# Combining the expert outputs inside the next attention layer, and spreading a gate chain over the loop that follows

**Profile.** The page is one execution under the profiler, slowest core; times in us unless marked ns, Lnnn a source line. Parts: engine busy times, 40 slices in busy tenths (PEclk is TensorE's granted clock), DMA queues, the critical chain, the costliest instruction groups (busy, mean ns, idle before and its releaser), DMA issues. The chain is left out here.

```text
span 1307.0 us, 26004 instructions
## 1 busy us (share of the span) xinstructions
PE 1060.1 (81%) x9758; PEld 826.0 (63%) x9778; DVE 654.6 (50%) x1430; ACT 517.7 (40%) x1006; POOL 539.4 (41%) x650
## 2 busy tenths in 40 slices
PE   6889999999988752899991487834989996978897
PEld 4665666656655432899991365623878774767786
DVE  3346656655654531221114443335666676896665
ACT  1445555545544321233230131214555554553443
POOL 7766766766777732122214460021432316340000
PEclk8999999999989755899996698976999998999999
DMA  5567567577544427999972453255678875210000
GB/s 174 180 238 271 190 249 273 172 261 266 191 161 152 164 100 267 327 344 398 341 261 73 142 174 127 65 160 168 200 270 283 278 255 200 66 50 17 9 17 25
DMA packets 104698, 247.04 MB, mean 189 GB/s; under 512 B 16576, under 2 KB 54416, under 8 KB 98576
## 3 DMA queue, kind: packets, MB, share of 16 engines
q1 hardware_dynamic: 71488, 129.24, 28.6%
q0 software_dynamic: 33104, 116.33, 26.2%
HBM read 171.98 MB, written 73.53 MB: 188 GB/s over the span
## 5 line engine op out<-in xcount | busy, mean ns | idle before, releaser
L1075 POOL DMA_INDIRECT r_buf<-in_rpe,r_cur x288 | 279.9, 972 | 125.2 <-issue 69.7
L779 DVE TENSOR_REDUCE a_nm<-a_sc 128x4 f32<-128x1024 f32 (+2 forms) x106 | 121.7, 1148 | 127.5 <-PE a_sc L500 124.6
L645 ACT ACTIVATE a_pT<-a_tr 128x1024 f32<-128x1024 f32 (+1 forms) x106 | 102.3, 965 | 132.1 <-PE a_tr L502 132.1
L500 PE MATMUL a_sc<-a_km,a_qm 32*128 32x256 f32 (+2 forms) x968 | 120.2, 372 | 4.1 <-DVE a_nm L779 4.1
L502 PE MATMUL a_tr<-a_qm,a_km 32*128 32x256 f32 (+2 forms) x968 | 118.6, 369 | 2.9 <-ACT a_pT L645 2.9
L500 PEld LDWEIGHTS a_sc<-a_km,a_qm 32*128 32x128 f32 x968 | 77.8, 190 | 42.0 <-issue 35.0
L1290 ACT ACTIVATE e_h<-e_ph,e_b 128x128 f32<-128x128 f32 x184 | 52.6, 368 | 115.2 <-PE e_ph L1249 115.2
L1249 PEld LDWEIGHTS e_ph<-e_xsT,e_w 128*128 128x128 f32 x736 | 87.5, 195 | 2.8 <-DVE e_xsT L1304 1.7
L1249 PE MATMUL e_ph<-e_xsT,e_w 128*128 128x128 f32 x736 | 88.0, 279 | 1.0 <-DVE e_xsT L1304 1.0
L1260 PE MATMUL e_po<-e_w,e_h 128*128 128x256 f32 x368 | 85.7, 388 | 0.0
L2327 PE MATMUL x_banks<-x_ident,x_rows 128*128 128x128 f32 x576 | 75.7, 275 | 12.2 <-DMA x_rows<-pos_rows 9.4
(11 more groups left out here) (337 smaller groups left out, 2137.9 us busy)
## 6 DMA issues: line engine op xcount, KB each, us to landing
pos_rows<-r_buf POOLq DMA_DIRECT2D x72, 512.0 KB
x_rows<-pos_rows SPq DMA_DIRECT2D x72, 512.0 KB, 4.6
e_w<-in_w POOLq DMA_DIRECT2D x23, 1024.0 KB, 6.3
e_w<-in_w SPq DMA_DIRECT2D x23, 1024.0 KB, 8.4
xs_by_expert<-a_zeros SPq DMA_DIRECT2D x32, 608.0 KB
r_buf<-in_rpe,r_cur POOLq DMA_INDIRECT x288
work<-centred SPq DMA_DIRECT2D x8, 528.0 KB, 6.3
xq<-runmax SPq DMA_DIRECT2D x8, 512.0 KB, 6.4
```

Source lines behind the costliest of these rows:

```text
L500: last_s = pe.matmul(out, lhsT, rhs, start=(s[0] == L1), stop=True, skip_group_check=True)
L645: act.activation(pT[n % 4][:, :, 0:width], bank_of("t", at)[:, :, 0:width], ACT.Exp).then_inc(s_exp, 1)
L779: dve.tensor_reduce(dst, src, AX.X, ALU.max, negate=True).then_inc(s_max, 1)
L1075: pool.indirect_dma_start(out=self.buf[i][:, j, :], out_offset=None, in_=self.dram["rpe"], in_offset=bass.IndirectOffsetOnAxis(ap=self.cur ...
```

**Timings so far.**

| what | before |
|---|---|
| median of three runs | 1303.44 us (1302.92 to 1305.17) |
| the profiled execution's own time | 1308.55 us |
| its span in the trace | 1307.0 us |
| TensorE matmul busy | 1060.1 us (81%) |
| VectorE busy | 654.6 us (50%) |
| ScalarE busy | 517.7 us (40%) |
| GpSimd busy | 539.4 us (41%) |
| DMA, mean over the span | 189 GB/s |

**Reference program.**

```
x = _layernorm(x + _L0_ffn_ref(x, ...))      # top-1 experts; the sum and the norm are the "combination"
x = _layernorm(x + _L1_attn_ref(x, ...))     # q, k, v, rotary, softmax over 256 keys; result is x4
x = _layernorm(x + _L1_xattn_ref(x, ctx, ctx, ...))
x = _layernorm(x + _L1_ffn_ref(x, ...))

def _L1_xattn_ref(q, k, v, igate_w, ..., rpe, ..., hops):
    pos_emb = rpe[hops]                                       # table rows, 256 x 256 of them
    gate_in = concat([q, k, v]); ig = gate_in @ igate_w.T + igate_b; fg = gate_in @ fgate_w.T + fgate_b
    csum = cumsum(log_sigmoid(fg)); log_D = csum[s] - csum[t] + ig[t]  (lower triangle)
    max_log_D = max(log_D); D = exp(log_D - max_log_D)        # running maxima and decays
    k_hop = einsum('bhvc,vmhc->bhvm', q, pos_emb)             # the table loop
    C = (q k^T / sqrt(DH) + k_hop) * D
    h = C / (maximum(abs(sum(C)), exp(-max_log_D)) + EPS) @ v
    return layernorm_per_head(h) * (1 + ln_w) + ln_b
```

**Modification.**

`moe_combine`, `mlstm_gates`, `load_queries` and `query_block` are gone as blocks.

- Layer 1's GpSimd issues the sixteen gathers; VectorE sums and normalises four tiles ahead of pass 0 and four more within each pass, straight into the tile that layer 1 transposes. x3 is no longer written or read.
- The turned x4 is copied into the query tiles `xq`, which stay in SBUF; x4T is no longer written or read. The gate matmuls read `xq`, and the context is loaded once for all eight elements at the block's start and kept for the scores.
- GpSimd clears `qblk` after its table rows and fills it pass by pass; the last pass's part is shared by three engines at the end. The passes are unrolled.
- The gate chain runs inside the table loop at groups 2, 4, 5, 6 and 17 on VectorE, 3 and 7 on ScalarE and 16 on TensorE; the loads of the first two maxima move from the loop's load steps 6 and 7 to 16 and 17. The later schedule starts at group FIRST + 5 and has a stride of 11 groups (FIRST + 2 and 12 before; FIRST is 20).
- The loads of `lnw` and `lnb` go behind the first load of table rows.

```diff
-            moe_combine(nc, dram, x2, tile_pos[:], wtop[:])
-        layer1_attention(nc, dram, attention, rows.rest)
-        until_layer1.close()
...
-                mlstm_gates(nc, dram, aT, eT, lambda sp: load_queries(sp, dram, xqs, s_xq, ctx_tile, s_ctx), (store,))
-                query_block(nc, qblk, xqs[0], s_xq)
-                cross_attention_and_experts(nc, dram, centred, store, qblk, xqs, work, s_xq, s_ctx, aT, eT)
+            layer1_attention(nc, dram, attention, rows.rest, x2, tile_pos[:], wtop[:], xq, ctx_tile, store, qblk)
+        until_layer1.close()
+        cross_attention_and_experts(nc, dram, centred, store, qblk, xq, work, aT, eT)
...
 # layer1_attention, GpSimd
+            for i in range(TT):
+                pool.indirect_dma_start(
+                    out=x[:, i, :], out_offset=None, in_=dram["ys"],
+                    in_offset=bass.IndirectOffsetOnAxis(ap=tile_pos[:, i:i + 1], axis=0)).then_inc(s_got[i], 16)
             pool_share(pool)
+            pool.memset(store[:], 0.0).then_inc(s_cleared, 1)
+            pool.wait_ge(s_cleared, 1)
+            for t in range(PASSES - 1):
+                fill(pool, pool.tensor_copy, t, range(4))
+            fill(pool, pool.tensor_copy, PASSES - 1, (3,))
...
 # layer1_attention, VectorE
+            def sums(t):
+                for i in range(4 * t, 4 * t + 4):
+                    dve.wait_ge(s_got[i], 16)
+                    dve.scalar_tensor_tensor(x[:, i], x[:, i], wtop[:, i:i + 1], x2[:, i], ALU.mult, ALU.add)\
+                        .then_inc(s_sum, 1)
...
+            def norms(t):
+                dve.wait_ge(s_cmv, 4 * t + 4)
+                dve.wait_ge(s_crstd, t + 1)
+                for p in range(2):
+                    for i in range(4 * t + 2 * p, 4 * t + 2 * p + 2):
+                        ins = dve.tensor_scalar(x[:, i], x[:, i], cmv[:, i, 0:1], crstd[:, i:i + 1],
+                                                ALU.subtract, ALU.mult)
+                    ins.then_inc(s_x[p], 1)
...
 # layer1_attention, the loads and the turned x4
-            for p in range(2):
-                load_x(p, p)
-                load_c(p, p)
+            sp.dma_start(ctx_tile, dram["cT"].rearrange("b p k s -> p b k s")).then_inc(s_cT, 16)
...
-                act.copy(x4T[p][:], pm[p][:]).then_inc(s_copied[p], 1)
+                b = 2 * (t - 1) + p
+                act.copy(xq[:, :, b].rearrange("p v k s -> p k v s"),
+                         pm[p][:].rearrange("p k (v s) -> p k v s", v=QT)).then_inc(s_copied[p], 1)
...
 # cross_attention_and_experts
-            return FIRST + 2 + 12 * q
+            return FIRST + 5 + 11 * q
...
+            sp.wait_ge(s_qk, SLABS)
+            sp.dma_start(gf, dram["gate_f"].rearrange("b h s -> (b h) s")).then_inc(s_gates, 16)
+            sp.dma_start(gi, dram["gate_i"].rearrange("b h s -> (b h) s")).then_inc(s_gates, 16)
...
-                if at in (6, 7):
-                    load_max(at - 6)
+                if at == 8:
+                    sp.wait_ge(s_m, 1)
+                    sp.dma_start(dram["runmax"], m).then_inc(s_runmax, 16)
+                if at in (MAXIMA, MAXIMA + 1):
+                    load_max(at - MAXIMA)
...
+            GATE_ROWS = {2: 0, 4: 1, 5: 2, 6: 3, HALVES + 1: 4}
```

More of the change, by code:

```diff
@@ L1336, in _ @@
                 finish(FULL, i - REST[0])
[L1339 to L1412, removed]
@@ L1436, in layer1_attention @@
         eps = sb("eps", [P, 1])
-        x = two("x", [P, QT, D])
+        x = sb("x", [P, TT, D])
+        cst = sb("cst", [P, TT, 6])
+        cmv = sb("cmv", [P, TT, 2])
+        clnv = sb("clnv", [P, TT])
+        crstd = sb("crstd", [P, TT])
         xT = two("xT", [P, KT, S])
-        cT = two("cT", [P, KT, S])
         qT = two("qT", [P, KT, S])
@@ L1462, in layer1_attention @@
         s_x = sems("x")
-        s_cT = sems("cT")
+        s_got = [sem(f"got{i}") for i in range(TT)]
+        s_sum = sem("sum")
+        s_cst = sem("cst")
+        s_cmv = sem("cmv")
+        s_clnv = sem("clnv")
+        s_crstd = sem("crstd")
+        s_cT = sem("cT")
+        s_cleared = sem("cleared")
+        s_filled = sem("filled")
         s_step = sems("step")
@@ L1483, in layer1_attention, with turned_out, fill @@
         PASSES = B // 2
+        def turned_out(t):
+            return (t + 1) * STEPS1 + 6 if t + 1 < PASSES else PASSES * STEPS1 + 2
+        def fill(eng, copy, t, hps):
+            for p in range(2):
+                eng.wait_ge(s_copied[p], turned_out(t))
+            for hp in hps:
+                of = slice(32 * hp, 32 * hp + 32)
+                src = xq[of, 0, 2 * t:2 * t + 2].rearrange("p b k v -> p (k v) b")
+                dst = qblk[of].rearrange("p k v n -> p (k v) n")[:, :, 8 * hp + 2 * t:8 * hp + 2 * t + 2]
+                copy(dst, src).then_inc(s_filled, 1)
         @block.sync
         def _(sp):
[L1487 to L1493, removed]
             def store(t, p, tail):
@@ L1507, in store @@
                                  gates[p][8 * g:8 * g + 8, :]).then_inc(s_sent_g[p], 16)
-            for p in range(2):
-                load_x(p, p)
-                load_c(p, p)
+            sp.dma_start(ctx_tile, dram["cT"].rearrange("b p k s -> p b k s")).then_inc(s_cT, 16)
             with sp.Fori(0, PASSES - 1) as t:
                 for p in range(2):
-                    sp.wait_ge(s_x_read[p], t + 1)
-                    load_x(2 * t + 2 + p, p)
+                    store(t, p, (t + 1) * STEPS1 + 4)
                 for p in range(2):
[L1517 to L1520, removed]
+                    sp.wait_ge(s_sent[p], 16 * t + 16)
                     sp.wait_ge(s_sent_g[p], 32 * t + 32)
@@ L1540, in turn @@
                     for qt in range(QT):
-                        ins = pe.transpose(pm[p][:, k, qt * P:(qt + 1) * P], src[p][:, qt, k * P:(k + 1) * P], ident[:])
+                        ins = pe.transpose(pm[p][:, k, qt * P:(qt + 1) * P], src[:, qt, k * P:(k + 1) * P], ident[:])
                 ins.then_inc(s_step[p], 1)
@@ L1553, in turn_x4 @@
                 pe.wait_ge(s_x4[p], t)
-                turn(t, p, n, x4)
+                turn(t, p, n, x4[p])
             def gates_of(t, p, n):
                 free(t, p, n)
-                pe.wait_ge(s_cT[p], 16 * t)
+                b = 2 * (t - 1) + p
+                if b == 0:
+                    pe.wait_ge(s_cT, 16)
+                halves = pm[p][0:16, 0].rearrange("p (v s) -> p v s", v=QT)
                 for k in range(KT):
-                    pe.matmul(pm[p][0:16, 0], gw[:, k, :], x4T[p][:, k, :], start=(k == 0), stop=False)
+                    pe.matmul(halves, gw[:, k, :], xq[:, :, b, k, :], start=(k == 0), stop=False)
                 for k in range(KT):
-                    ins = pe.matmul(pm[p][0:16, 0], gwc[:, k, :], cT[p][:, k, :], start=False, stop=(k == KT - 1))
+                    ins = pe.matmul(pm[p][0:16, 0], gwc[:, k, :], ctx_tile[:, b, k, :], start=False, stop=(k == KT - 1))
                 ins.then_inc(s_step[p], 1)
@@ L1609, in one_pass @@
                     ins.then_inc(s_pv[p], 1)
-            one_pass(0, True)
-            with pe.Fori(1, PASSES) as t:
-                one_pass(t, False)
+            for t in range(PASSES):
+                one_pass(t, t == 0)
             for p in range(2):
@@ L1627, in root, with combined_roots @@
                 act.activation(rstd[p][:], lnv[p][:], ACT.Exp, scale=-0.5).then_inc(s_rstd[p], 1)
+            def combined_roots(t):
+                own = slice(4 * t, 4 * t + 4)
+                act.wait_ge(s_cmv, 4 * t + 4)
+                act.activation(clnv[:, own], cmv[:, own, 1], ACT.Ln, bias=eps[:]).then_inc(s_clnv, 1)
+                act.wait_ge(s_clnv, t + 1)
+                act.activation(crstd[:, own], clnv[:, own], ACT.Exp, scale=-0.5).then_inc(s_crstd, 1)
             def x4_turned(t, p, n):
@@ L1662, in one_pass @@
                         gates_of(t, p, 5)
-            one_pass(0, True)
-            with act.Fori(1, PASSES) as t:
-                one_pass(t, False)
+            act.wait_ge(s_w, 1)
+            combined_roots(0)
+            for t in range(PASSES):
+                one_pass(t, t == 0)
             for p in range(2):
@@ L1672, in _ @@
                 gates_of(PASSES, p, 1)
+            act.wait_ge(s_cleared, 1)
+            fill(act, act.copy, PASSES - 1, (2,))
         @block.vector
@@ L1692, in _ @@
             dve.wait_ge(s_w, 6)
+            def sums(t):
[3 more added lines that the diff above has]
+                        .then_inc(s_sum, 1)
+                for i in range(4 * t, 4 * t + 4):
+                    dve.wait_ge(s_sum, i + 1)
+                    dve.bn_stats(cst[:, i], x[:, i]).then_inc(s_cst, 1)
+                for i in range(4 * t, 4 * t + 4):
+                    dve.wait_ge(s_cst, i + 1)
+                    dve.bn_aggr(cmv[:, i], cst[:, i]).then_inc(s_cmv, 1)
+            def norms(t):
+                dve.wait_ge(s_cmv, 4 * t + 4)
```

(211 more changed lines are left out.)

39 lines of the change are left out of this document (19 added, 20 removed).

**Predicted.** The prediction took the kernel around the change to be bound by hand-overs between stages, with TensorE idle. Its terms, 20 + 15 + 28 + 2 - 4 = 61 us, took 1303.4 to 1242; it predicted 1241 us, range 1228 to 1254.

**Effect.** Change in run time: -5.0%.

The changed kernel takes 1237.99 us (median of four runs, 1235.52 to 1240.55) against 1303.18 us for the kernel before on the same chips; the ratio is 0.9504 with a 95% interval of 0.9473 to 0.9535. That is 65 us less. The profiled execution took 1240.55 us, with a span of 1238.5 us.

The account below looks back on a forecast made before the run.

Parts of the forecast that it names:

- Layer 1 starts once four tiles are normalised: Start of layer 1: first transpose put at 716 instead of 736.23, without sixteen tiles going to DRAM and back; 20 us saved.
- the gathers to be slowed by the context load: Start of layer 1: a 2 MB context load runs beside the gathers, so the first transpose was put at 716.
- The four reload waits of 18.1 us go: Layer 1's passes: TensorE's four later waits for reloads from DRAM go, less 3 us for VectorE's sums; 15 us saved.
- the allowance of 3 us: Layer 1's passes: 3 us left for VectorE summing four more tiles in each pass, inside its idle time.
- The hand-over into the table loop shrinks: Between layer 1 and first score matmul: 29.7 us shrink to the last pass's fill, about 1 us; 28 us saved.
- The wait for the bias row goes: Ahead of the table loop: the 2.6 us wait for the bias row goes; 2 us saved.
- The loop loses 4 us to the gate chain and the moved loads: Table loop: gate chain and two later maxima loads enter; engines have room, but waits sit in program order; 4 us lost.
- the 0.9 us at which the change would have ended slower: Table loop: gate chain and moved loads delay each of 72 groups by 0.9 us, eating 65 us: about 1307; slower 0.02.
- the wait in program order: Table loop: each wait of the gate chain and moved maxima loads sits in the engines' program order; 4 us lost.
- Everything behind the loop: Stages after the table loop: the prediction's sum has no term; the stage table lists its forecast as 0.

**Why the prediction was right, and where its terms were off.**

The forecast was 1241 us (range 1228 to 1254) and the measurement 1238 us. The main cause is the one forecast: TensorE had stood idle at hand-overs between stages and at reloads. Between the start of the combination and the score matmuls the change took 72 us away (21.2 at the start of layer 1, 21.3 in its passes, 29.6 behind it), nearly all of it such idle time; some 4 us are work that had run at a slower clock. TensorE's busy time over the whole kernel stayed at 1060 us.

1. *Layer 1 starts once four tiles are normalised, 20 us saved.* The first transpose comes 13.8 us behind the start of the combination instead of 35.0: 21.2 us. The size was right, the reason only in part. The forecast put the delay down to sixteen tiles going to DRAM and back. With all sixteen tiles awaited again, but kept in SBUF, the first transpose came 29.6 us behind the start. So 15.8 us are the early start, and the 5.4 that remain are put down to the trip and the extra block. The forecast also expected the gathers to be slowed by the context load that now runs beside them: the first gathered tile was summed 7.0 us after its gather was issued, against 2.9 before. That the context load is the reason was not tested.

2. *The four reload waits of 18.1 us go, less 3 us for VectorE's added sums: 15 saved.* The passes got 21.3 us shorter; this is the term that was mis-sized most. The kernel before with x3 loaded once at the start, and no sums in the passes, ran them in 103.4 us against 101.9 in the changed kernel, so the sums cost nothing that shows and the allowance of 3 us was not needed. Unrolling the passes alone left them at 122.4 us, so the straight-line code is not the cause. What the sum left out is the clock behind the waits. From the first transpose to the end of the fourth pass's value products the changed kernel's TensorE is busy for 94.8 us; before it was 99.1 us, with a clock of 0.85 and 0.94 in the third and fourth pass, where it is now 1.00. Of the 21.3 us some 17 are thus idle time and 4.3 the clock. The windows of the third and fourth pass before, then of the fourth after (length, busy us of PE, PEld, DVE, ACT, POOL, clock, DMA share, GB/s):

```profile
791.00:825.30 34.30, 26.82 (x120) 21.11 (x120) 9.09 (x22) 8.04 (x22) 0.00 (x0) 0.85 0.26 86
825.30:856.20 30.90, 26.05 (x121) 20.23 (x120) 11.10 (x31) 8.05 (x22) 0.00 (x0) 0.94 0.22 69
```

```profile
789.10:814.80 25.70, 24.58 (x122) 19.14 (x121) 13.29 (x36) 8.25 (x22) 7.28 (x11) 1.00 0.07 22
```

In these two passes before, TensorE had waited 9.50 and 4.28 us for x; behind the 3.14 us wait of the second pass the clock stayed at 1.00. The Trainium skill, on its page "TensorE: Matmul & The Clock Gate", section "HAM oscillation — how this bites in real kernels", says that a wait for a transfer can send the array back to its slower clock, so that the work behind it starts cold; the trace agrees for the two longer waits.

3. *The hand-over into the table loop shrinks to about 1 us of fill, 28 saved.* It went from 38.5 to 8.9 us, 29.6 saved. The fills themselves (1.31 us on VectorE) lie beside the last gate matmuls. TensorE's two waits there before were these:

```profile
PE x_banks L2298 <- PEq L1877: 18.6, 1, 18.6
PE g_pt L1861 <- ACT g_en L1824: 14.2, 1, 14.2
```

Of their 32.8 us there are 3.9 left, one wait ahead of the first score matmul that the profile puts down to TensorE's own sequencer (PEq). The forecast put the time before at 29.7 us and what is left at 1 us; both were about 3 us too small, and the difference came out right by luck. With the gate chain put back as a chain of its own ahead of the loop, the kernel took 11.9 us more, so this chain alone is some 11 us of the term; that the rest are reloads, the full fill and block starts was not tested one by one.

4. *The wait for the bias row goes, 2 saved.* The wait of 2.6 us is gone, and the stretch that held it is 2.7 us shorter.

5. *The loop loses 4 us to the gate chain and the moved loads.* It lost 8.3 us in the profiled execution (0.12 us for each of the 72 groups, far from the 0.9 us at which the change would have ended slower). The reason held for a part only. The chain costs 2.6 us inside the loop: with the chain ahead of the loop 134.7 us pass from the sixteenth group to the loop's end, with it inside 137.3. A load of maxima waits 3.9 us in the SyncE queue for the chain's transposes, and the table rows behind it come late; that is the wait in program order that the forecast named. The larger part is a cost that it left out, the place of eight short loads in the SyncE queue: they held back the fourth load of table rows by 3 us, TensorE waited 2.32 us for it and then ran at 0.50 of its clock (1.2 GHz). With six of them moved ahead of the wait for the first scores the loop took 186.3 instead of 191.7 us. This price is not a fixed one: in the kernel that awaited all sixteen tiles, with the loads in the same place, the wait was 0.79 us, the clock stayed at 1.00 and the loop took 187.6 us, 4.2 more than before.

6. *Everything behind the loop: no term.* The profiled execution was 3.2 us shorter there, with the same work; where the kernel before had a granted clock of 0.91 in one stretch of 20 us, it was 1.00. Variants of the changed kernel took 216.6 to 216.9 us there, as before, and the kernel before with x3 loaded at the start 214.2, so no effect of the change is shown here.

The forecast's two largest errors, 6 us too little saved in the passes and 4 us too little lost in the loop, went opposite ways; that the total came out 3 us from the forecast is in part luck.

**What to carry to other kernels.**

Where the engine that bounds a kernel waits at stage borders, list what ended each wait and how many tiles the next stage needs to begin: starting layer 1 after four tiles instead of sixteen was worth 15.8 us, three times the 5.4 us left for the DRAM trip and block start. A chain of short dependent steps with a latency of some 11 us is best cut up and placed between the groups of a loop that TensorE bounds: there it cost 2.6 us, and these because a load in the queue waited for the chain's last link with the loop's own loads behind it. Price a wait by the clock that follows it as well as by its own length, and look at the order of the DMA queue when loads are moved: six loads of about half a microsecond each, issued ahead of one that the loop waits for, cost the loop 5.4 us in one execution, where the slower clock followed, and about 1 us in the sixteen groups behind it in another, where it did not.

**What the runs showed of the hardware that was not expected.**

The clearing of the query block by GpSimd now falls into layer 1, and VectorE was held by it. The timeline after, first one group of four norms in a pass without the clearing, then the clearing, the same four, and the copies into the block that follow the clearing:

```profile
757.22 1.38 DVE L1656 TENSOR_SCALAR c_x<-c_x,c_cmv,c_crstd 128x256 f32<-128x256 f32 x4
...
780.69 6.92 POOL L1732 MEMSET qblk<- 128x8192 f32 x1 [4.57 <-DMA pos_rows<-r_buf]
...
782.05 8.05 DVE L1656 TENSOR_SCALAR c_x<-c_x,c_cmv,c_crstd 128x256 f32<-128x256 f32 x4
...
787.68 6.17 POOL L1430 COPY qblk<-xq 32x512 f32<-32x512 f32 x8
```

Four norms that take 1.38 us took 8.05 us: the first took 5.72 us and ended 0.2 us after the clearing, and the other three took 0.85 to 0.87 us each, in turns with GpSimd's copies. The Trainium skill, page "SBUF — State Buffer", section "Who interferes with whom", says that such a VectorE instruction can take the pair of ports that VectorE shares with GpSimd, and that the later of the two is then blocked until the first has ended; the trace agrees. Here clearing and copies cost about 0.8 us (the pass behind took 25.7 us, the two before it 24.9 each), as the norms had time to spare; in the kernel that awaited all sixteen tiles the clearing met the x4 norms ahead of the queries, and TensorE waited 3.1 us.

The part of the program ahead of the change, which is the same in all these kernels, ended between 690.8 and 704.7 us in the seven profiled executions. Stages have therefore been compared from the start of the combination, and a difference of a few microseconds between the totals of two single executions says little here.
